# The opening of a long fused kernel: orders of VectorE, ScalarE and TensorE written anew, and weights turned in one transfer each

### What is the reference?

```python
# L0 cond: S4 kernels K (32 x 512) from parameters; causal convolution, skip, length mask
y = irfft(rfft(x) * rfft(K))[..., :512] + x * D;  y = y * mask
# L0 ffn: layernorm, then two linear layers with int8 fake quantisation of rows and of weights, gelu between
x1 = x + dyn_quant_linear(gelu(dyn_quant_linear(layernorm(y), w1, b1)), w3, b3)
# L1 cond: W, plus top-2 of 8 gated rank-16 adapters; L1 ffn: a matrix made of 8 bit planes (pos - neg masks)
# L2 cond: W and b, plus an own rank-16 adapter per batch row (gathered)
# L2 ffn: W and b, plus experts weighted by softmax of q.k scores
# L3 cond: a 32 x 32 matrix per batch row (gathered); L3 ffn: W, bias, averaged adapters
```

### Which lines change?

1. The orders of the calls on VectorE, ScalarE and TensorE, from the first convolution to the end of the first pair (chunk 0, with the first stage of chunk 1), are written out call by call. Helpers are cut into single tiles, and `pair` loses its `opening` case. The loop over the later pairs keeps its order.
2. On the sync queue each integer weight is turned in one transfer of 128 x 2048 after its fourth part is ready, in place of four of 128 x 512; w1q and w3q get another layout for it. The second weight is issued before the rows of the second layer, no longer between rows 1 and 2.
3. The load of w1 is issued ahead of the mask planes, no longer behind them.
4. The scales of w1 are spread by a broadcast left operand against the identity; four VectorE diagonals and a settling memset go.
5. ScalarE's `residual` waits for x2_lo as well, tile by tile.

The diff, cut:

```diff
-        w1q = sb("w1q", [128, KD, D], bf16)
+        w1q = sb("w1q", [128, KD, KD, 128], bf16)       # w3q alike
 # sync engine
+            sp.dma_start(w1n, w1.rearrange(kp, p=128)).then_inc(ld["w1"], 16)
             for i in range(2):
                 half = slice(16 * i, 16 * i + 16)
                 sp.dma_start(planes[:, 0, half], masks_p[:, half]).then_inc(sem["masks"][i], 16)
                 sp.dma_start(planes[:, 1, half], masks_n[:, half]).then_inc(sem["masks"][i], 16)
-            sp.dma_start(w1n, w1.rearrange(kp, p=128)).then_inc(ld["w1"], 16)
             def turn_weight(i):
-                for o in range(KD):
-                    sp.wait_ge(sem["wq_int"], 4 * i + o + 1)
-                    sp.dma_start_transpose((w1q, w3q)[i][:, :, 128 * o:128 * o + 128], wint[i][:, o, :]
-                                           ).then_inc(sem["wq_turned"][i], 16)
+                sp.wait_ge(sem["wq_int"], 4 * i + KD)
+                sp.dma_start_transpose((w1q, w3q)[i][:, :, :, :].rearrange("p o k m -> p (o k) m"),
+                                       wint[i][:, :, :].rearrange("p o n -> p (o n)")).then_inc(sem["wq_turned"][i], 16)
             turn_rows(0, sem["clip1"])
-            turn_rows(0, sem["clip2"], (0, 1))
             turn_weight(1)
-            turn_rows(0, sem["clip2"], (2, 3))
+            turn_rows(0, sem["clip2"])
 # ScalarE
             def residual(c, outs=range(KD)):
                 for o in outs:
+                    act.wait_ge(sem["x2_lo"], c * KD + (o + 1))
...
+            kernels(0), w2_rows(0), w2_rows(1), rounded_weight(0, 0), adapters(8), w2_rows(2), w2_rows(3)
+            adapters(9), rounded_weight(0, 1), adapters(10), rounded_weight(0, 2), adapters(11)
...
+            t2(0, 2), t2(0, 3), i2(2), i2(3), kernels(1), row_scales(0), kernels(2), m1_hi(2), x1_hi(0, 0)
+            m1_hi(3), x1_hi(0, 1), split_hi(2), adapter_row_hi(0), x1_hi(0, 2), adapter_row_hi(1), x1_hi(0, 3)
...
 # VectorE
+            factors(0, first, HC), request_rows(), kernel_skip(0, first), weight_scale(0), adapter_inputs_low()
+            angles(rest, T - HC), masked_row(0, 0), clipped_weight(0, 0), row_stats(0, 0), masked_row(0, 1)
+            clipped_weight(0, 1), clipped_weight(0, 2), row_stats(0, 1), norm(0, 0, True), clipped_weight(0, 3)
...
+            first_clip2(2), first_clip2(3), m1_low(1), bw_low(), w_lo(0), m1_low(2), kernel_skip(1, rest)
+            x1_sum(0, 0), x1_sum(0, 1), x1_low(0, 0), m1_low(3), x1_low(0, 1), x1_sum(0, 2), x1_sum(0, 3)
...
 # TensorE
             def weight_scales():
-                pe.wait_ge(sem["sw_diag"], 1)
+                pe.wait_ge(sem["wq_scale"], 1)
                 for o in range(KD):
-                    last = mm(U[:, 128 * o:128 * o + 128], one, gx[:, o, :], True, True)
+                    last = mm(U[:, 128 * o:128 * o + 128], wsc[:, o:o + 1].to_broadcast([128, 128]), ident, True, True)
...
+            w2(0), kernels(0), w2(1), w2(2), weight_scales(), adapters(8), adapters(9), w2(3), conv(0, 0, True)
+            adapters(10), conv(0, 1, True), adapters(11), conv(0, 2, True), adapters(12), adapters(13), m1(0, 0)
+            adapters(14), m1(0, 1), conv(0, 3, True), adapters(15), m1(1, 0), g1(0, 0, True), m1(1, 1), g1(0, 1)
+            m1(0, 2), m1(0, 3), m1(1, 2), g1(0, 2), m1(2, 0), bw(0), m1(3, 0), m1(1, 3), m1(3, 1), bw(1)
+            g1(0, 3), bw(2), bw(3), m1(3, 2), m1(2, 1), m1(2, 2), m1(2, 3), kernels(1), kernels(2)
+            row_scales(0), g2(0, 0, True), g2(0, 1, True), g2(0, 2, True), m1(3, 3), g2(0, 3, True)
+            first_main(2, 0), first_main(0, 0), first_main(0, 1), first_main(2, 1), first_main(1, 0)
+            first_main(3, 0), first_main(1, 1), first_main(3, 1), first_main(2, 2), first_ranks()
+            first_main(0, 2), first_main(1, 2), conv(1, 0), conv(1, 1)
...
-            pair(0, 1, opening=True)
```

More of the change, by code:

```diff
@@ L19 @@
 AW = 128 + E
+STEPS = 66
 SX1, SM1, SW, SBD = 16.0, 16.0, 1024.0, 64.0
@@ L81, in build @@
         Wrf = sb("Wrf", [128, KD, E])
-        w1q = sb("w1q", [128, KD, D], bf16)
-        w3q = sb("w3q", [128, KD, D], bf16)
+        w1q = sb("w1q", [128, KD, KD, 128], bf16)
+        w3q = sb("w3q", [128, KD, KD, 128], bf16)
         Wc = sb("Wc", [128, NP, KD, D], fp16)
@@ L141, in build @@
         planes = mid(0, 32, u8).rearrange("p (s g n) -> p s g n", s=2, g=32)
-        first_toep = [toep[:, 0], toep[:, 1]] + [w[:, :, :].rearrange("p k n -> p (k n)").bitcast(fp32).rearrange(
-            "p (s n) -> p s n", s=2) for w in (qT, w3q)]
+        first_toep = [toep[:, 0], toep[:, 1]] + [w.bitcast(fp32).rearrange("p (s n) -> p s n", s=2) for w in (
+            qT[:, :, :].rearrange("p k n -> p (k n)"), w3q[:, :, :, :].rearrange("p o k m -> p (o k m)"))]
         wint = [mid(4 * i, 4, bf16).rearrange("p (o n) -> p o n", o=KD) for i in range(2)]
@@ L450, in _, with rounded_weight, integer_weight @@
                 adapters(n)
-            def rounded_weight(i):
+            def rounded_weight(i, o):
                 wn = (w1n, w3n)[i]
[L455 to L463, removed]
+                if o == 0:
+                    act.wait_ge(sem["wq_scale"], i + 1)
+                A(wn[:, o, :], wn[:, o, :], Id, bias=magic, scale=wrs[:, 4 * i + o:4 * i + o + 1]
+                  ).then_inc(sem["wq_rounded"], 1)
+            def integer_weight(i, o):
+                act.wait_ge(sem["wq_clipped"], 4 * i + o + 1)
+                A(wint[i][:, o, :], (w1n, w3n)[i][:, o, :], Id, bias=nmagic).then_inc(sem["wq_int"], 1)
             def kernels(i):
@@ L471, in w2_rows @@
             def w2_rows(i):
+                if i == 0:
+                    act.wait_ge(sem["w2_bits"], 1)
                 act.wait_ge(sem["w2_ps"], i + 1)
                 A(W2T[:, i, :], ZB[i][:, :], Cp, scale=rscl).then_inc(sem["w2_ready"], 1)
[L475 to L483, removed]
             def split_hi(n):
@@ L492, in m1_hi, with adapter_row_hi, scale_row, bw_hi @@
                 A(M1[:, 0, k, :], ZB[k][:, :], Cp, scale=SM1).then_inc(sem["m1_hi"], 1)
[L494 to L500, removed]
+            def adapter_row_hi(g):
+                if g == 0:
+                    act.wait_ge(sem["bg_gathered"], 16 * HC)
+                    act.wait_ge(sem["kd_written"], 32)
+                    act.wait_ge(sem["k_rest_written"], 16)
+                A(BG[:, 0, g, :], bgs[:, g], Cp, scale=SW).then_inc(sem["bg_hi"], 1)
+            def scale_row():
+                act.wait_ge(sem["sw_ps"], 1)
+                A(sw1[:, :], U[:, :], Cp).then_inc(sem["sw_row"], 1)
+            def bw_hi():
+                act.wait_ge(sem["bw_ps"], 1)
+                A(BW[:, 0, :], U[:, :], Cp, scale=SM1).then_inc(sem["bw_hi"], 1)
             def last_weight_hi(k):
@@ L538, in gated_hi, with x2_hi @@
                 A(hhl[:, 0, :], U[:, :], Cp, scale=1.0 / SW).then_inc(sem["hg_hi"], 1)
-            def x2_hi(c):
-                for o in range(KD):
+            def x2_hi(c, outs=range(KD)):
+                for o in outs:
                     act.wait_ge(sem["x2_ready"], c * KD + (o + 1))
@@ L575, in softmax_exp, with residual @@
                 A(gat, lg, ACT.Exp, scale=32.0 ** -0.5 / SW).then_inc(sem["ex_ready"], 1)
-            def residual(c):
-                for o in range(KD):
+            def residual(c, outs=range(KD)):
+                for o in outs:
+                    act.wait_ge(sem["x2_lo"], c * KD + (o + 1))
                     A(x1T[:, o, :], x1T[:, o, :], Id, bias=vec[:, V_B2 + o:V_B2 + o + 1]
@@ L585, in expert_weights, with results @@
                 A(hhl[:, 0, :], U[:, :], Cp, scale=1.0 / SW).then_inc(sem["hw_hi"], 1)
-            def results(c):
-                for o in range(KD):
+            def results(c, outs=range(KD)):
+                for o in outs:
                     act.wait_ge(sem["x3_sum"], c * KD + (o + 1))
@@ new lines, in _ @@
+            adapters(9), rounded_weight(0, 1), adapters(10), rounded_weight(0, 2), adapters(11)
+            integer_weight(0, 0), integer_weight(0, 1), rounded_weight(0, 3), waves(1, rest), adapters(12)
+            integer_weight(0, 2), t1(0, 0), integer_weight(0, 3), scale_row(), adapters(13), t1(0, 1)
+            rounded_weight(1, 0), i1(0), rounded_weight(1, 1), i1(1), integer_weight(1, 0), adapters(14)
+            split_hi(0), t1(0, 2), rounded_weight(1, 2), rounded_weight(1, 3), i1(2), integer_weight(1, 1)
@@ L790, in _, with request_rows, adapter_inputs_low, condition_index @@
             link(TT(Q2, va, vb, Su))
[L792 to L802, removed]
+            def request_rows():
+                step(TS(lmask[:, :], cst[:, C_REV:C_REV + D], itf[:, I_LEN:I_LEN + 1], None, ALU.is_lt))
+                step(TS(LB, e8, itf[:, I_LANG:I_LANG + 1], 5.0, ALU.is_equal, Mu))
+                link(TT(gtmp.rearrange("p (g b) -> p g b", b=8), itf[:, I_AD:I_AD + B].rearrange("p (g b) -> p g b", b=8),
+                        bc(cst[:, C_D8:C_D8 + 8], [128, 8, 8], 1), Mu))
```

(173 more changed lines are left out.)

174 lines of the change are left out of this document (91 added, 83 removed).

### Where does the old version spend its time?

The page is one execution under the profiler, slowest core; times in us unless marked ns, Lnnn a source line. Parts: engine busy times, 40 slices in busy tenths (PEclk is TensorE's granted clock), DMA queues, the critical chain, the costliest instruction groups (busy, mean ns, idle before and its releaser), DMA issues.

```text
span 447.4 us, 7776 instructions
## 1 busy us (share of the span) xinstructions
PE 399.5 (89%) x3016; PEld 210.2 (47%) x3016; DVE 339.4 (76%) x760; ACT 182.1 (41%) x289; POOL 85.3 (19%) x92
## 2 busy tenths in 40 slices
PE   0479577499979999999999999999999999999995
PEld 0346233255544554546455454645554555344441
DVE  7879996587999959598866959896778843556564
ACT  3765457464427544023762302467322153221211
POOL 0002266001120400021220002026720000033433
PEclk9999899599999999999999999999999999999999
DMA  7969526892011133301214230111330000098662
GB/s 230 423 197 342 126 71 168 195 371 95 1 25 14 23 70 131 112 9 26 25 24 118 95 94 0 23 23 30 84 123 0 1 1 1 0 180 173 150 157 94
DMA packets 57517, 45.04 MB, mean 101 GB/s; under 512 B 41456, under 2 KB 43536, under 8 KB 56848
## 3 DMA queue, kind: packets, MB, share of 16 engines
q1 hardware_dynamic: 56336, 42.28, 34.2%
q0 software_dynamic: 1152, 2.36, 2.2%
HBM read 30.92 MB, written 4.28 MB: 79 GB/s over the span
## 4 chain that ended last, share of the span: by engine, by line
PE 53%; DVE 26%; ACT 7%; DMA 5%; issue 4%; SPq 3%; POOL 1%; POOLq 0%; DVEq 0%; ACTq 0%
PE out L1186 29%; PE row L1186 8%; PE misc L1186 5%; PE row L1277 5%; DMA X<-w 4%; PE row L1179 3%; DVE mid L881 2%; DVE mid L880 2%; DVE small L832 2%; DVE row_tiles L840 2%; DVE row_tiles L839 1%; ACT mid L528 1%; PE turned L1186 1%; DVE small L827 1%; DVE mid L991 1%
## 5 line engine op out<-in xcount | busy, mean ns | idle before, releaser
L1186 PE MATMUL row<-row_tiles,X 128*128 128x512 f16 x192 | 44.4, 380 | 1.1 <-DVE X L996 1.1
L1186 PE MATMUL out<-mid,M 128*128 128x512 f16 x192 | 44.3, 380 | 0.2
L1186 PE MATMUL out<-Wqk,mid 128*128 128x512 f16 x192 | 43.1, 379 | 0.6 <-DVE mid L964 0.2
L1186 PE MATMUL out<-mid,Wc 128*128 128x512 f16 x192 | 42.8, 380 | 0.0
L1186 PE MATMUL out<-mid,Wf 128*128 128x512 f16 x192 | 42.7, 379 | 0.0
L509 ACT ACTIVATE row_tiles<-row_tiles,cst,small 128x512 f32<-128x512 f32 x32 | 25.9, 808 | 40.7 <-DVE small L834 40.3
L378 POOL TENSOR_TENSOR small<-small,cst 128x1 f32<-128x1 f32 x16 | 6.9, 434 | 179.2 <-DVE small L829 141.3
L415 POOL TENSOR_TENSOR mid<-mid,gamma_row 128x512 f32<-128x512 f32 x16 | 20.3, 1268 | 95.7 <-DVE mid L1165 95.7
L1277 PE MATMUL row<-toeplitz,x_in_chunk 128*64 128x512 f32 (+3 forms) x224 | 33.4, 454 | 3.1 <-issue 3.1
L386 POOL TENSOR_TENSOR row_tiles<-row_tiles,b_row 128x512 f32<-128x512 f32 x16 | 20.6, 1297 | 75.4 <-DVE row_tiles L870 75.3
L1186 PEld LDWEIGHTS row<-row_tiles,X 128*128 128x128 f16 x192 | 18.5, 98 | 24.7 <-DVE X L996 2.1
(11 more groups left out here) (246 smaller groups left out, 759.2 us busy)
## 6 DMA issues: line engine op xcount, KB each, us to landing
toeplitz<-s_kernels SPq DMA_DIRECT2D x14, 512.0 KB, 4.3
x_in_chunk<-xT SPq DMA_DIRECT2D x16, 256.0 KB, 4.6
out<-mid SPq DMA_DIRECT2D x16, 256.0 KB, 2.6
mid<-masks_p SPq DMA_DIRECT2D x2, 1024.0 KB, 11.0
mid<-masks_n SPq DMA_DIRECT2D x2, 1024.0 KB, 13.0
X<-w SPq DMA_DIRECT2D x2, 1024.0 KB, 15.6
Wf<-AsN SPq DMA_DIRECT2D x1, 1024.0 KB, 7.8
X<-Wc SPq DMA_DIRECT2D x1, 1024.0 KB, 11.0
```

Of the source, the lines that this page charges most:

```text
L1186: last = P.matmul(o, lhsT(a), rhs(b), start=start and n == 0, stop=stop and n == NP)
```

### What were the times without the change?

| what | value |
|---|---|
| time, median of 3 | 448.23 us (448.21 to 448.28) |
| profiled execution, its own time | 449.24 us |
| its span | 447.4 us |
| PE (TensorE) busy | 399.5 us (89%) |
| DVE (VectorE) busy | 339.4 us (76%) |
| ACT (ScalarE) busy | 182.1 us (41%) |
| POOL (GpSimd) busy | 85.3 us (19%) |
| chain that ended last | PE 53%, DVE 26%, ACT 7%, DMA 5%, issue 4%, SPq 3% |

### What was expected?

Bound by a VectorE, ScalarE and sync-queue chain before M1's first products at 91.3 us, by TensorE afterwards. 448.2 - 6.5 (opening) - 3.0 (first pair) = 438.7 us, range 432.5 to 445.5.

### Faster or slower?

Run time went down by 1.6%.

The changed kernel takes 441.49 us (median of four, 440.17 to 442.66) against 448.22 us of the kernel before beside it. The ratio is 0.9839, with a 95% interval from 0.9818 to 0.9861: 6.7 us less. The profiled execution after took 442.66 us, with a span of 440.8 us; it is the slowest of the four.

What follows compares the result with a forecast made beforehand.

Steps and rivals of the forecast that it cites:

- the wait for w1: Opening: the chain waits for w1 until 27.2 us; issuing it first, with the diagonals dropped, was counted as 1.3 us.
- the four issues of the second weight: Sync queue near the opening's end: the w3q issues take 5.22 us between second-layer rows; 5.2 us counted as won.
- The opening as a whole: Everything before the first products with M1: 6.5 us counted as won, 5.2 us from issues and 1.3 us from w1 and diagonals.
- the 10.9 us of waits: TensorE standing 7.9 us for turned rows and 3.0 us for row scales; 6.5 us of it counted as won.
- the own adapters' wait in the first pair: First pair: TensorE waited 3.0 us for the own adapters' low part; all counted as filled with condition products.
- The way to slower: First kernels behind a bit-plane product with late masks: first convolution 2 to 3 us later, nothing filled, about 450.5 us; chance 0.08.

### Why the time fell by 6.7 us, and where the forecast of 9.5 us was off

**The main cause.** The time fell from 448.2 to 441.5 us because the opening, all that stands ahead of the first pair, ends about 7 us earlier: TensorE's first product with M1, the first of that pair, began at 91.1 us before and at 83.8 and 84.5 us in two executions after. From the next pair on all is as before (276.3 us to the end in both). Two things act together in the opening. The new orders of VectorE and ScalarE have the integers of the second layer's last row ready at 76.0 us in place of 80.8 us (there are two buffers for rows, and the last two now wait 0.9 us for the transfer of the first), and those of the second weight at 64.4 us in place of 75.9 us. Because the weight is ready so early, its transfer can go ahead of the rows on the sync queue, which before stood in front of the last two rows for 5.2 us. With the weights turned as before, in four transfers each and the second weight between the second and the third row, and all else of the change kept, the kernel took 445.7 us (ratio 0.9931 to the kernel before, against 0.9839 and 0.983 for the changed kernel): about 3 us of the gain (0.0069 of 448.6) come from the orders with the earlier load of w1 and the dropped diagonals, which no run takes apart from the orders, and about 4 us more once the queue is clear. With one transfer for each weight, alone, in the old place, the old kernel won only 1.0 us. So neither part has the gain by itself. In the old orders the last row's issue stood only 1.6 us behind its integers (82.5 and 80.8 us), and ScalarE had waited 0.25 us for the buffer of those integers, so a queue with nothing in front could have won some 2 us at most; in the new orders, with the old way of turning, the integers were ready at 74.8 us and the weight left the queue at 77.2 us, with the third row still in front of the last: 3.7 us. A run with the old orders and the second weight ahead of the rows was not made; there the weight's integers come after those of the first two rows (75.9 us against 71.1 and 74.6 us), so all rows would have waited for it.

**That the wait for w1 goes and with the diagonals brings 1.3 us: the wait went, the price is not settled.** VectorE began the scales of w1 at 25.1 us in place of 27.2 us, and its first masked row at 35.3 us in place of 36.5 us. But it waits 2.7 us at that place still, for the first S4 kernels in place of w1. And the 2.2 us that it waited for w1 in the trace of before were 0.9 and 0.5 us in two executions with the same orders (with one transfer for each weight, and with TensorE kept busy), so one trace does not give the price. With the load put back behind the masks the changed kernel took 443.4 us beside 441.3 us; the two intervals overlap. In that trace the scales began only 0.4 us later, but TensorE stood 4.1 us for them and then ran its first convolution at a granted clock of 0.50, in 3.8 us in place of 2.4. The four diagonals took 0.8 us of the chain before; no run leaves them out alone.

**That the four issues of the second weight stand in the chain for 5.2 us, and all of it is won with the weight ahead of the rows and one issue for it: right in effect, wrong in its reason.** All 5.2 us were put down to the queue alone; in the old orders one transfer for each weight brought 1.0 us, and in the new ones the clear queue brought about 4 us. A transfer of 128 x 1024 had held the queue for 1.36 us, and I took width to be nearly free. One of 128 x 2048 held it for 2.0 to 2.3 us in the profile after and for 4.3 us in the old kernel's place. The number of transfers does not matter: with four transfers ahead of the rows the kernel took 441.3 us, the same as with one. The place matters, and the orders that make it possible.

**The opening as a whole, forecast 6.5 us: right in size, in part by luck.** It measured 7.3 and 6.6 us in two executions. The forecast had 5.2 us from the queue and 1.3 us from w1 and the diagonals, and nothing from the new orders of the rows; the runs show about 4 us with the queue and about 3 us with the rest. Of the 10.9 us of waits that it started from, 2.3 us were for a row of the first layer at 64 us, and 0.2 us lay at 166 us, behind the opening. A single start of M1 is loose, too: with four transfers in place of one, and the same median time, it came at 86.7 us. The sum did not name TensorE's clock. Before, the granted clock was 0.50 from 81 to 90 us, after the long wait, and eight products of the second layer took 3.57 us; in the two executions after they took 1.89 and 3.41 us, so the half speed did not go in every one. Once the first two traces were seen I took the clock for 2 to 3 us of the gain, and that was wrong: with TensorE kept busy through the wait in the old kernel the clock stayed at 1.00, but the time fell by 0.9 us only; M1 then waited 1.26 us for VectorE's x1.

**That all 3.0 us of the own adapters' wait in the first pair are filled: this is the term of the sum that was too large.** The wait was filled, but the pair became about 1 us shorter, not 3. It took 79.95 us before; in two executions after it took 80.65 and 78.9 us. The other traces agree: over five executions with the new order of the pair it took 77.9 to 80.65 us, 79.1 on average, and over four with the old order 79.95 to 80.3 us, 80.2 on average. With the first pair put back to its old order, and only the opening new, the kernel took 443.1 us, ratio 0.9858 against 0.983 and 0.9839: again about 1 us, and that lies within the intervals. In place of the 3.0 us stands a wait of about 2 us for a turned row at 129 us, and in one of the two executions 6 us at a granted clock of 0.60 and 0.83 behind it. When the product that waits there was moved behind three others, the time did not change (441.9 us): the wait for the row went, and one of 1.0 us for VectorE's low part came at 136 us. VectorE, which feeds TensorE there, is busy for 28.6 of the 30 us from 100 to 130 us, and its work up to 126.5 us and then the turning of the row (4.5 us) end the wait in the chain. That a free product placed in one gap is missing in the next is my reading of this; the one product moved is all that was tried. With 6.5 us and 1 us the forecast would have been 440.7 us.

**The way to slower** (the first kernels behind the bit planes, the late masks) did happen in part: the masks are now the first long wait of the chain, 13.4 us. They held the first kernels, and with them VectorE for 2.7 us. It cost nothing on balance in this trace, since before VectorE stood 2.2 us for w1 and began its scales 2.1 us later: its first masked row came at 35.3 us, before at 36.5 us.

### What carries over to other kernels?

Read a shared queue by what stands in front of the late item, and ask at the same time when that item is ready: here the one transfer in the old place brought 1 us with late rows, and the clear queue about 4 us with early ones, so two parts of a change must be tried together before one of them is dropped. A wait on the bound engine that an order fills is won only as far as its feeder is ahead; where the feeder is busy all through, expect most of the wait to come back elsewhere (here 2 of 3 us). And price a half-speed stretch by the wait that would follow it at full speed, not by the products' own time.

### What was not expected of the hardware?

- The granted clock after a wait of about 2 us was 0.60, then 0.83, in one execution of the changed kernel and 1.00 in another. The Trainium skill, "TensorE: Matmul & The Clock Gate", in "What's actually happening", says of the start of a kernel that the number of slow products changes from run to run of the same kernel; here the slow products in the middle of one change too. The executions of the changed kernel lie between 440.2 and 443.4 us.
- One transfer that turns 128 x 2048 of bf16 held the sync queue's issue for 2.0 to 4.3 us in different kernels, four of 128 x 512 for 5.2 to 6.6 us. What decides between them was not tried; the mean busy share of the DMA engines meanwhile was 0.37 at 2.0 us, 0.85 at 2.3 us and 1.08 at 4.3 us.
